# Fewer stored parts, loads put off, a first stage in another order, and the bias added a stage sooner

## What was changed

- First stage: the first group of tokens is asked for ahead of the constants; the padding of the regions goes out after the third group, that of the spare rows after the eighth, each with a semaphore of its own, and only the first holds the scatters back. VectorE computes a group's positions ahead of the statistics of a later group.
- Projection: queries are stored as middle, high, low and once more high, nine pieces of a slot for each group instead of ten. The operands of the maxima for heads 2 and 3 and all full operands are loaded at the start of the next stage.
- GpSimd adds the bias during the projection, a group at a time, instead of at once in attention.
- TensorE waits for VectorE's memsets at the first weighted sum and no longer at the start.

The diff, cut to its core:

```diff
-QSEQ, KSEQ = "hhhml", "hmlhm"
+SLOTS = 5
+PARTS = "mhl", "hml"
...
 def phase_first
-            sp.dma_start(g.const[:, 0:C_DIAG], d.const[:, 0:C_DIAG]).then_inc(s_small, 16)
-            sp.dma_start(g.wr[:], d.router_w).then_inc(s_small, 16)
-            sp.dma_start(g.br[:], d.router_b.partition_broadcast(P)).then_inc(s_small, 16)
             for n in range(groups):
                 sp.dma_start(xt[:, 4 * n:4 * n + 4, :], d.x[:, cols(n)].rearrange("p (j d) -> p j d", d=D))\
                     .then_inc(s_src[n], 16)
-
-            fill_padding(sp, d, "a", g.s_filled["a"])
+                if n == 0:
+                    sp.dma_start(g.const[:, 0:C_DIAG], d.const[:, 0:C_DIAG]).then_inc(s_small, 16)
+                    sp.dma_start(g.wr[:], d.router_w).then_inc(s_small, 16)
+                    sp.dma_start(g.br[:], d.router_b.partition_broadcast(P)).then_inc(s_small, 16)
+                if n == 2:
+                    fill_regions(sp, d, "a", g.s_filled["a"])
+            fill_spare(sp, d, "a", g.s_spare["a"])
...
-            pool.wait_ge(g.s_filled["a"], 32)
+            pool.wait_ge(g.s_filled["a"], 16)
             for t in range(groups):
                 pool.wait_ge(s_pos, t + 1)
                 scatter_group(nc, pool, d, g, t)
+            pool.wait_ge(g.s_spare["a"], 16)
             pool.wait_ge(g.s_put, 16 * NT)
...
-                dve.drain()
-                if choose:
-                    nc.vector.tensor_reduce(best[:, s], logit[:, s], AX.X, ALU.max)
-                dve.drain()
-                if choose:
-                    nc.vector.tensor_tensor(eq[:, s], logit[:, s],
-                                            best[:, s].unsqueeze(2).to_broadcast([P, 4, E]), ALU.is_equal)
-                if live(fresh):
-                    for j in range(4):
-                        nc.vector.bn_stats(stats[:, s, j, :], xt[:, 4 * fresh + j, :])
                 if place:
                     dve.wait_ge(s_rank, t)
...
                 dve.drain()
+                if choose:
+                    nc.vector.tensor_reduce(best[:, s], logit[:, s], AX.X, ALU.max)
                 if place:
                     nc.vector.tensor_reduce(posf[:, o], row[:, o], AX.X, ALU.add)
+                dve.drain()
+                if place:
+                    nc.vector.tensor_copy(g.pos[:, 4 * t - 4:4 * t], posf[:, o]).then_inc(s_pos, 1)
+                if choose:
+                    nc.vector.tensor_tensor(eq[:, s], logit[:, s],
+                                            best[:, s].unsqueeze(2).to_broadcast([P, 4, E]), ALU.is_equal)
+                if live(fresh):
+                    dve.wait_ge(s_src[fresh], 16)
+                    for j in range(4):
+                        nc.vector.bn_stats(stats[:, s, j, :], xt[:, 4 * fresh + j, :])
...
 def phase_attend
                 sp.wait_ge(s_lo, 2 * n + 1)
-                store(n, 0, 0, "hh")
-                store(n, 0, 2, "hml")
+                store(n, 0, 0, "mhl")
+                store(n, 0, 3, "h")
...
-                if 2 <= n < 2 + NBUF:
+                if n in (2, 3):
                     load_max_parts(sp, d, g, n - 2, 0, n - 2)
-                if n in (6, 7):
-                    load_parts(sp, d, g, n - 6, 0, n - 6)
+
+        @block.gpsimd
+        def _(pool):
+            for n in range(groups):
+                pool.wait_ge(s_xn, n + 1)
+                rows = x[:, 4 * n:4 * n + 4, :]
+                nc.gpsimd.tensor_tensor(rows, rows, g.bproj[:].unsqueeze(1).to_broadcast([P, 4, D]), ALU.add)
...
 def phase_attention_last
+            load_parts(sp, d, g, 0, 0, 0)
+            for head in (2, 3):
+                load_max_parts(sp, d, g, head, 0, head)
+            load_parts(sp, d, g, 1, 0, 1)
             for s in range(2):
                 sp.wait_ge(g.s_out[s], 16 * STORES * (NT // 8))
-            fill_padding(sp, d, "b", g.s_filled["b"])
+            fill_regions(sp, d, "b", g.s_filled["b"])
+            fill_spare(sp, d, "b", g.s_spare["b"])
...
             pe.wait_ge(s_init, 16 * 2 * NBUF)
-            pe.wait_ge(s_one, 5)
...
                     if p == 0:
+                        if at == 1:
+                            pe.wait_ge(s_one, 5)
...
-            x = g.xt
-            nc.gpsimd.tensor_tensor(x, x, g.bproj[:].unsqueeze(1).to_broadcast([P, NT, D]), ALU.add)
             pool.drain()
```

More of the change, by code:

```diff
@@ L36 @@
 TROWS = MAX0 + 2
-QSEQ, KSEQ = "hhhml", "hmlhm"
+SLOTS = 5
+PARTS = "mhl", "hml"
 STORES = 4
-QPART = 2
 SROWS = 4 * DH
@@ L42 @@
 SLOTSTEP = DH * DIMSTEP
-BATCHSTEP = len(KSEQ) * SLOTSTEP
+BATCHSTEP = SLOTS * SLOTSTEP
 PBLK = L
@@ L101, in __init__, with fill_regions @@
         self.counts = counts
-def fill_padding(sp, d, turn, done):
+def fill_regions(sp, d, turn, done):
     to = bass.AP(tensor=d.sorted[turn].tensor, offset=0, ap=[[ROW, P], [REGION * ROW, E], [1, ROW]])
@@ L109, in fill_padding, with fill_spare @@
     sp.dma_start(to, rows).then_inc(done, 16)
+def fill_spare(sp, d, turn, done):
     sp.dma_start(d.sorted[turn][E * REGION:, :], d.padding[E * P:, :]).then_inc(done, 16)
@@ L238, in normalise @@
                 last.then_inc(s_xn, 1)
-            dve.wait_ge(s_small, 3 * 16)
-            nc.vector.tensor_copy(xn[:, :, D:D + 1], g.const[:, C_TOK:C_TOK + NT].unsqueeze(2))
             iota = g.const[:, C_IOTA:C_IOTA + E].unsqueeze(1).to_broadcast([P, 4, E])
@@ L248, in _ @@
                 s, o = t % 2, (t + 1) % 2
+                if t == -1:
+                    dve.wait_ge(s_small, 3 * 16)
+                    nc.vector.tensor_copy(xn[:, :, D:D + 1], g.const[:, C_TOK:C_TOK + NT].unsqueeze(2))
                 if live(turned):
                     normalise(turned)
-                if live(fresh):
-                    dve.wait_ge(s_src[fresh], 16)
                 if choose:
@@ L284, in _ @@
                         .then_inc(s_var, 1)
-                if place:
-                    nc.vector.tensor_copy(g.pos[:, 4 * t - 4:4 * t], posf[:, o]).then_inc(s_pos, 1)
                 if choose:
@@ L400, in live, with piece @@
             return 0 <= n < groups
+        def piece(s, z, name):
+            return part[:, s, z, PARTS[z].index(name), :]
         @block.sync
@@ L412, in store @@
             def store(n, z, slot, parts):
-                hi = part[:, n % 2, z, 0, :]
-                step = 0 if parts == "hh" else HALF
-                src = bass.AP(tensor=hi.tensor, offset=hi.offset, ap=[list(hi.ap[0]), [step, len(parts)], [1, HALF]])
+                at = PARTS[z].index(parts)
+                first = part[:, n % 2, z, at, :]
+                src = bass.AP(tensor=first.tensor, offset=first.offset,
+                              ap=[list(first.ap[0]), [HALF, len(parts)], [1, HALF]])
                 to = bass.AP(tensor=d.qk.tensor,
@@ L492, in _ @@
                         pe.wait_ge(s_hi, 2 * t + z + 1)
-                        nc.tensor.matmul(psQ[z][t % 2][:], minus[:], part[:, t % 2, z, 0, :],
+                        nc.tensor.matmul(psQ[z][t % 2][:], minus[:], piece(t % 2, z, "h"),
                                          start=False, stop=True, skip_group_check=True)\
@@ L500, in _ @@
                         pe.wait_ge(s_mid, 2 * t + z + 1)
-                        nc.tensor.matmul(psQ[z][t % 2][:], minus[:], part[:, t % 2, z, 1, :],
+                        nc.tensor.matmul(psQ[z][t % 2][:], minus[:], piece(t % 2, z, "m"),
                                          start=False, stop=True, skip_group_check=True)\
@@ L534, in _ @@
                         act.wait_ge(s_less1, 2 * t + z + 1)
-                        nc.scalar.copy(part[:, t % 2, z, 1, :], psQ[z][t % 2][:]).then_inc(s_mid, 1)
+                        nc.scalar.copy(piece(t % 2, z, "m"), psQ[z][t % 2][:]).then_inc(s_mid, 1)
                 n, s = t + 2, t % 2
@@ L542, in _ @@
                         act.wait_ge(s_less2, 2 * t + z + 1)
-                        nc.scalar.copy(part[:, t % 2, z, 2, :], psQ[z][t % 2][:]).then_inc(s_lo, 1)
+                        nc.scalar.copy(piece(t % 2, z, "l"), psQ[z][t % 2][:]).then_inc(s_lo, 1)
                 n, s = t + 1, (t + 1) % 2
@@ L549, in _ @@
                             act.wait_ge(s_out[s], 16 * STORES * (n // 2))
-                        nc.scalar.copy(part[:, s, z, 0, :], psQ[z][s][:]).then_inc(s_hi, 1)
+                        nc.scalar.copy(piece(s, z, "h"), psQ[z][s][:]).then_inc(s_hi, 1)
 def phase_experts(nc, d, g, tag):
@@ L785, in load_parts @@
     at = head * (2 * L) + batch * (BATCHSTEP - DIMSTEP)
-    q = bass.AP(tensor=d.qk.tensor, offset=at + QPART * SLOTSTEP, ap=[[DIMSTEP, 3 * DH], [0, 3], [1, L]])
+    q = bass.AP(tensor=d.qk.tensor, offset=at, ap=[[DIMSTEP, 3 * DH], [0, 3], [1, L]])
     k = bass.AP(tensor=d.qk.tensor, offset=at + L, ap=[[DIMSTEP, 3 * DH], [SLOTSTEP, 3], [1, L]])
@@ L1350, in _ @@
             steps(pool, step, -1, 64)
-            pool.wait_ge(g.s_filled["b"], 32)
+            pool.wait_ge(g.s_filled["b"], 16)
+            pool.wait_ge(g.s_spare["b"], 16)
```

(3 more changed lines are left out.)

## The program it belongs to

```python
x = x + 0.5 * ffn(layernorm(x))      # "a": top-1 of 8 experts, a * sigmoid(g), then w2
x = x + attn(layernorm(x))           # softmax(q k^T * scale + phi_bias) v, then @ w_proj + b_proj
x = x + 0.5 * ffn(layernorm(x))      # "b"
```

## Baseline

| what | value |
| --- | --- |
| median of three runs | 1100.52 us (1099.37 to 1100.77) |
| the profiled execution's own time | 1099.96 us |
| its span | 1098.1 us |
| busy: TensorE, VectorE, ScalarE, GpSimd | 89%, 83%, 66%, 33% of the span |
| GpSimd's 32 scatters of the first stage | 31.5 us busy, first at 21.41 us, last from 61.43 us |
| first instruction of the experts' stage after it | 64.52 us |
| first instructions of projection and of attention | 185.84 us, 244.52 us |
| GpSimd's addition of the bias | 8.13 us from 245.55 us |
| TensorE's granted clock, slice 9 and 10 of 40 (220 to 247, 247 to 275 us) | 0.8, 0.5 |

### Profiler output for the unedited kernel

One profiled execution on the slowest core, in us unless ns is written; L12 is line 12 of the kernel. 1 busy time (PEld: TensorE's weight loads), 2 busy tenths in 40 slices (PEclk: granted clock), 3 DMA queues, 4 the chain that ended last, 5 costly groups with the idle time before them and its releaser, 6 DMA issues. The chain is left out here.

```text
span 1098.1 us, 36187 instructions
## 1 busy us (share of the span) xinstructions
PE 975.8 (89%) x11666; PEld 545.1 (50%) x11667; DVE 910.4 (83%) x1801; ACT 726.9 (66%) x1573; POOL 360.7 (33%) x468
## 2 busy tenths in 40 slices
PE   5559995956999999999999999999999998739998
PEld 4549995521333333333333333333333336739997
DVE  6738885628999999999999999999999988648886
ACT  1124442642888888888888888888888885314443
POOL 1724443003232332323233232323323232634433
PEclk9999998885999999999999999999999999559999
DMA  9622222783222222222222222222222333822221
GB/s 289 271 78 71 67 66 70 227 276 82 66 74 62 74 71 60 71 70 66 73 63 71 69 63 74 71 64 72 71 62 70 99 96 109 331 87 67 67 64 34
DMA packets 84957, 106.70 MB, mean 97 GB/s; under 512 B 15835, under 2 KB 68065, under 8 KB 84368
## 3 DMA queue, kind: packets, MB, share of 16 engines
q1 hardware_dynamic: 79344, 93.51, 28.4%
q0 software_dynamic: 5568, 12.63, 3.4%
HBM read 74.14 MB, written 36.55 MB: 101 GB/s over the span
## 5 line engine op out<-in xcount | busy, mean ns | idle before, releaser
L1126 DVE TENSOR_REDUCE nmax<-psS 128x1 f32<-128x1024 f32 x512 | 600.9, 1218 | 39.0 <-PE psS L979 33.5
L1269 ACT ACTIVATE big<-psE 128x512 f32<-128x512 f32 x1024 | 553.0, 598 | 104.4 <-PE psE L964 101.9
L964 PE MATMUL psE<-qop,kop 122*32 122x512 bf16 x4096 | 319.0, 386 | 4.5 <-ACT big L1269 3.0
L1341 POOL TENSOR_TENSOR big<-big,const 128x512 f32<-128x512 f32 x128 | 162.9, 1272 | 442.9 <-ACT big L1269 442.9
L997 PE MATMUL psV<-big,vst 128*9 128x256 f32 x4096 | 265.9, 379 | 1.3
L979 PE MATMUL psS<-maxop 32*128 32x512 bf16 x1024 | 176.4, 395 | 31.6 <-DVE nmax L1126 16.1
L997 PEld LDWEIGHTS psV<-big,vst 128*9 128x9 f32 x4096 | 101.5, 90 | 115.7 <-issue 12.3
L964 PEld LDWEIGHTS psE<-qop,kop 122*32 122x32 bf16 x4096 | 90.7, 95 | 132.0 <-ACT big L1269 59.8
L979 PEld LDWEIGHTS psS<-maxop 32*128 32x128 bf16 x1024 | 48.0, 91 | 191.8 <-issue 114.8
L733 ACT ACTIVATE sigb<-psGb,w1sb 128x128 f32<-128x128 f32 x156 | 44.6, 368 | 60.5 <-PE psGb L645 60.5
L733 ACT ACTIVATE siga<-psGa,w1sa 128x128 f32<-128x128 f32 x156 | 44.6, 369 | 59.1 <-PE psGa L645 59.1
(11 more groups left out here) (190 smaller groups left out, 918.9 us busy)
## 6 DMA issues: line engine op xcount, KB each, us to landing
maxop<-qk_parts SPq DMA_DIRECT2D x256, 64.0 KB, 1.9
qop<-qk_parts SPq DMA_DIRECT2D x64, 144.0 KB
kop<-qk_parts SPq DMA_DIRECT2D x64, 144.0 KB
weighted_sums<-osum SPq DMA_DIRECT2D x64, 128.0 KB
qk_parts<-part SPq DMA_DIRECT2D x16, 384.0 KB, 3.6
xsa<-sorted_a SPq DMA_DIRECT2D x39, 128.5 KB, 2.1
xsb<-sorted_b SPq DMA_DIRECT2D x39, 128.5 KB, 2.1
w1a<-in_w SPq DMA_DIRECT2D x1, 4128.0 KB
```

The lines of the kernel that those rows point to most:

```text
L964: last = nc.tensor.matmul(psE[BANK[turn]][32 * c:32 * c + 32, :], kop[b][0:TROWS, lo:lo + 32], qop[b][0:TROWS, half * HALF:(half + 1) * HALF],
L1126: nc.vector.tensor_reduce(nmax[r % 2][:, qt:qt + 1], psS[n % 2][:], AX.XY, ALU.max, negate=True).then_inc(s_max, 1)
L1269: nc.scalar.activation(prob[r % 2][:, lo:lo + HALF], psE[BANK[16 * (r % NBUF) + n]][:], ACT.Exp).then_inc(s_exp, 1)
L1341: nc.gpsimd.tensor_tensor(dst, dst, diag[:, 4 * h:4 * h + 4, :], ALU.mult).then_inc(s_diag, 1)
```

## Expected

Gains ahead of a barrier or the attention loop should shift the rest: 4.4 (first stage) + 6.1 (second stage) + 0.6 + 2.7 (attention's start) = 13.8 us, so 1100.5 becomes 1086.7 us, range 1082.5 to 1092.5 us.

## On the chip

Run time went down by 1.0%.

The changed kernel takes 1088.03 us (median of five runs, 1086.06 to 1092.3) against 1100.52 us: a ratio of 0.9899, 95% interval 0.9871 to 0.9927. That is 12.5 us less; 13.8 us were forecast, and the time lies within the range given.

What follows compares the result with a forecast made beforehand.

Steps and rivals of the forecast that it cites:

- First stage: First routing: padding lands first, positions release scatters, start at about 17.0 us instead of 21.41 us; 4.4 us gained.
- Projection: Second stage: with six of eight loads put off, last stores issued by about 237.6 us; 6.1 us gained.
- SyncE's line of issues: Projection: stores and loads in one line make ScalarE wait 2.94 us; last load goes out until 243.70 us.
- Attention's start: Attention's start: TensorE no longer waits for psV's memset, 0.6 us; bias added earlier frees VectorE, 2.7 us.
- The loads put off: Attention's start: loads moved out of the projection are wanted only after the first head's maxima, so they hide.
- the memset's wait: Attention's start: TensorE no longer waits for the memset of psV; 0.6 us gained.
- Experts "a": First experts' stage, without an edit: forecast gain 0.
- The way in which the time could have ended on the other side: Attention's start: TensorE at 1.2 GHz one slice more could add about 15 us, giving about 1102 us; chance of slower 0.03.
- GpSimd's additions in the projection: Projection: a smaller doubt that GpSimd's additions slow VectorE there; no size or separate chance given.

## Looking back

### Why the prediction was right, and where its sum was not

The main cause of the 12.5 us is the projection stage, 6.8 us shorter (58.68 to 51.91 us), followed by the first routing (4.0 us) and attention with the second routing (3.4 us). Each of the three came near its forecast (6.1, 4.4 and 3.3 us). What the forecast put at nothing and was not is the first experts' stage, in which no edit lies: it lost 2.1 us (and the second experts' stage 0.2 us), and so the two traces differ by 11.9 us and not by 13.8 us.

- First stage, forecast 4.4 us. Right in its mechanism: GpSimd's scatters of the rows start when the positions are there and no longer when the padding has landed, at 17.96 us instead of 21.41 us, and the stage is 4.04 us shorter (4.3 to 4.6 us in seven other runs with the same first stage). The size owes something to luck. The forecast had the start at 17.0 us; the 0.9 us from the end of the positions' cast to the scatter were left out, so the start moved by 3.45 us only, and from it to the stage's end it took 42.52 us instead of 43.11 us, which no step of it forecast. The kernel before varies by 1.1 us in this stage. With the old order of VectorE's work alone put back the stage was 1.7 us longer than in the changed kernel, with the old order of transfers alone 2.5 us longer, and the padding held the scatters again. Both parts are needed. That the spare rows' padding has a semaphore of its own shows no gain: with both paddings early and both waited for, the stage took 60.10 us.
- Projection, forecast 6.1 us, measured 6.8 us. The size was right by an argument that was half right. The forecast put all of it on SyncE's line of issues, in which six of eight loads (twelve of twenty issues) were put off, and did not price the tenth piece. ScalarE's wait for a part buffer, 2.94 us before, which it put down to that line, was 2.44 us with those loads gone and 2.96 us with the tenth piece back and the same loads gone. Put back alone, the tenth piece cost 2.2 us from the first store on, at equal issues; the loads put back alone cost 3.95 us, and twelve tiny transfers in their place 2.3 us. So bytes in the DMA engines account for about 3.8 us (2.2 + 1.6) and issues for 2.3 us; these add up to 6.1 us of the 6.8 us. The repeats of this part differ by 0.5 us, in one case by 1.8 us, so the split is good to about that.
- Attention's start, forecast 3.3 us (0.6 us because TensorE no longer waits for a memset, 2.7 us because GpSimd adds the bias earlier). Up to the first transposed maxima it came in at 3.55 us. With the bias alone put back late it vanished (15.70 us against 15.71 us before), so the bias decides. VectorE then stood 3.63 us for GpSimd instead of 2.74 us, so it was ready 0.9 us sooner than in the kernel before; the memset's wait may be behind that, but it was not undone by itself.
- The loads put off were to hide, and they did not quite. They go out ahead of the second table's padding (1.9 MB) in SyncE's line and moved it from 0.34 to 7.39 us after the stage's start. There the rows with the first maxima, issued 5.0 us behind it, met it in the DMA engines: the first exponential came 8.01 us after the transposition instead of 5.98 us. With the loads alone put back into the projection the padding was 11.8 us ahead and that time was 5.96 us, with the maxima as early as in the changed kernel; with the padding moved to another stage it was 5.96 us too, and with the bias alone late 5.97 us. So it takes both, earlier maxima and later padding.
- At the end of attention's stage that loss of 2.03 us does not show. With the second routing the stage took 727.30 us against 730.69 us before, 3.39 us less. With the bias early it took 726.7 to 727.8 us in ten kernels, whether the padding was in the way or not, and with the bias alone late 730.15 us, 2.85 us more (2.7 us forecast). How the loss comes back is in part open. The loop made up 0.58 us and the second routing 1.29 us, which no step of the forecast has. The second routing goes with TensorE's granted clock: in its first 24 us the mean was 0.85 in the three traces where it took 52.5 to 53.0 us, the changed kernel's among them, and 0.64 to 0.79 (0.72 in the kernel before) in the eleven where it took 53.9 to 54.8 us. Whether the later end of the loop brings the higher clock, or chance does, is not shown; the close fit of 3.39 to 3.3 us may be luck.
- Experts "a" were forecast as unchanged and lost 2.1 us. One more wait of GpSimd at the end of the first stage turns every fourth copy of a tile's weights from 0.70 us to 0.97 us; added to the kernel before by itself it made this stage 122.97 us instead of 121.2 to 121.3 us, 1.7 us of the 2.1 us. Nine kernels that have the wait and no more padding in this stage than the changed one took 122.4 to 123.4 us.
- The way in which the time could have ended on the other side, one slice more at TensorE's lower clock, did not happen. The granted clock was 0.5 from 236 to 256 us in the changed kernel and 1.0 from 266 us on. GpSimd's additions in the projection cost nothing: without them that stage took 51.35 us, within the 50.9 to 51.9 us of six kernels that have them and the same stores and loads (a seventh took 53.9 us, unexplained).

No version beats the changed kernel clearly. Moving the second table's padding beside the first experts' tiles gave 1088.39 us: attention with the second routing took 727.29 us, as long as in the changed kernel, and the experts' stage paid 1.4 us. Behind that stage's last load it gave 1094.31 us, since stores of results waited for it. The changed kernel with only GpSimd's wait handed to SyncE was not run.

### What to carry to other kernels

A gain at the head of a chain is only worth what the next wait leaves of it: look at which transfers the earlier work will now meet, and at what a transfer that is put off pushes back behind it. Then take the balance where all engines meet again: here 2.0 us lost at the first exponential were not to be found at the end of the stage. In a stage where stores and loads share one issuing queue and the DMA engines are 0.8 busy, price issues and bytes apart, by transfers that have the one without the other. And when a stage that no edit touches changes by one or two per cent, compare single instructions in it before calling it noise: here a pattern of every fourth copy gave the cause away.

### What was not expected of the hardware

- GpSimd's addition over 128 x 4096 elements shows 8.12 us in the trace, but its next instruction starts 5.97 us later, in the kernel before and in the changed kernel with the bias late alike, although VectorE's maxima, which it reads, were there 2.2 us (3.1 us with the bias late) ahead of its start. In the program a drain of GpSimd stands between the two. In eight pieces the same work shows 8 x 1.18 us = 9.4 us; each is followed by 2.2 us or more of waiting for VectorE, so a rest of an eighth of 5.97 us could not be seen there. What the 5.97 us are was not settled.
- A copy by VectorE of 128 x 1032 elements took 0.70 us beside a scatter of GpSimd's that was then 1.2 to 1.3 us long, and 0.95 to 0.97 us beside one that was 0.98 us long: the one or the other got longer. The Trainium skill, "SBUF — State Buffer", section "SBUF: two separate sides", tells of a pair of ports that GpSimd shares with some kinds of VectorE's instructions, held by whichever comes first for the whole instruction. That the two hinder each other agrees with it. The size does not quite: the scatter ran on for 0.43 us into the slow copy (102.14 + 0.98 - 102.69), and the copy lost only 0.25 us.
